# New issue orders for all engines of a cross-attention and FP4 feed-forward kernel, and unused TensorE products in the last steps

### What is the reference?

```python
attended = softmax(q @ k.T / 4 - (1 - mask) * 10000) @ v      # q: layernorm(x), k = v: context
x = x + attended @ W_o
def fp4(x):                       # blocks of 16 along the last axis
    scale = max(abs(block)) / 6   # at least 1e-12
    return nearest(GRID, abs(x / scale)) * sign(x) * scale
z = layernorm(x)
h = silu(fp4(z) @ fp4(w_gate).T) * (fp4(z) @ fp4(w_up).T)     # 704 columns
x = x + fp4(h) @ fp4(w_down).T
```

### What was edited?

All pieces stay what they were. Their order changes in `first_steps`, `step` and `last_steps` of every engine's program and in the lists of the rings; the branches `if s == 99`, which never ran, are gone. A new piece `fill(n)` issues n TensorE products of 512 columns into a bank that is not read any more. It is called 13 times in the `last_steps` of TensorE, for 44 products in all. In the ramp there are 20 calls of `warm` before and after.

The diff, cut to the start of the loads, of the maxima and of GpSimd's list, and to TensorE's end:

```diff
             def first_steps():                       # SyncE
+                x_load(of[0])
+                x_load(of[1])
                 load_ctx(of[0])
                 mask_load()
-                x_load(of[0])
-                x_load(of[1])
                 gate_or_up_load(0)
...
             def first_steps():                       # GpSimd
+                zero_q(0)
+                rstd1_of(of[0])
+                values(of[0])
+                normalize_q(of[0])
                 zero_q(1)
-                rstd1_of(of[0])
-                normalize_q(of[0])
-                values(of[0])
                 rstd1_of(of[1])
...
             def first_steps():                       # VectorE
                 statistics1(of[0])
-                k_lo(of[0])
                 moments1_of(of[0])
...
                 q_lo(of[0])
+                inverse(w_quant(0))
+                k_lo(of[0])
...
+            def fill(n):                             # TensorE
+
+                wide = ident_r[:, :].unsqueeze(1).to_broadcast([P, 4, P])
+                for _ in range(n):
+                    nc.tensor.matmul(TR.banks[0][:, :], ident_r[:, :], wide, start=True, stop=True)
...
                 for i in range(0, 2):                # TensorE, end of last_steps
                     project(of[7], i)
                 h_transposes(of[5], 1, 0)
                 gate_up(of[6], 1, 0)
+                fill(2)
                 h_transposes(of[5], 1, 1)
+                fill(6)
+                gate_up(of[6], 1, 1)
+                fill(3)
                 down(of[5], 1)
-                gate_up(of[6], 1, 1)
+                gate_up(of[6], 1, 2)
                 h_transposes(of[6], 0, 0)
-                gate_up(of[6], 1, 2)
-                h_transposes(of[6], 0, 1)
+                fill(5)
                 z_last_transposes(0)
                 z_last_transposes(1)
+                h_transposes(of[6], 0, 1)
+                fill(4)
                 down(of[6], 0)
                 for i in range(0, 3):
                     gate_up(of[7], 0, i)
-                for i in range(0, 2):
-                    h_transposes(of[6], 1, i)
-                for i in range(0, 3):
+                h_transposes(of[6], 1, 0)
+                fill(1)
+                gate_up(of[7], 1, 0)
+                h_transposes(of[6], 1, 1)
+                fill(5)
+                for i in range(1, 3):
                     gate_up(of[7], 1, i)
+                fill(1)
                 down(of[6], 1)
-                for i in range(0, 2):
-                    h_transposes(of[7], 0, i)
+                fill(1)
+                h_transposes(of[7], 0, 0)
+                fill(5)
+                h_transposes(of[7], 0, 1)
+                fill(5)
                 down(of[7], 0)
+                fill(1)
                 for i in range(0, 2):
                     h_transposes(of[7], 1, i)
+                fill(5)
                 down(of[7], 1)
```

More of the change, by code:

```diff
@@ L59 @@
[L59 to L66, removed]
+SCORES_FIRST = [*uses(0, "scores", range(0, 10)), (0, "max_t", 0), *uses(0, "scores", range(10, 16)),
+    *uses(1, "scores", range(0, 2)), (0, "max_t", 1), *uses(1, "scores", range(2, 11)), (1, "max_t", 0),
+    *uses(1, "scores", range(11, 16)), (1, "max_t", 1), *uses(2, "scores", range(0, 9)), (2, "max_t", 0),
+    *uses(2, "scores", range(9, 15))]
@@ L68 @@
     (0, "w_gate", 3)]
[L69 to L76, removed]
+FFN_USES = [(5, "down", 0), *uses(4, "gate", range(0, 3)), *uses(5, "h_t", range(2, 4)), (4, "gate", 3),
+    (4, "w_down", 2), (5, "down", 1), *uses(4, "gate", range(4, 6)), *uses(4, "h_t", range(0, 2))]
@@ L1005, in last_steps @@
+                run(out_of_values, at[2], 1)
+                run(max_rows, at[1], 0)
+                run(exp, at[2], 12)
+                run(z_mag, at[3])
+                run(tanh, at[4], 1, 1)
+                for hd in range(13, 15):
+                    run(exp, at[2], hd)
+                run(up_out, at[4], 1, 1)
+                run(tanh, at[4], 1, 2)
             def last_steps():
                 exp(of[5], 15)
-                up_out(of[3], 1, 1)
-                tanh(of[3], 1, 2)
+                exp(of[6], 0)
@@ L1041, in last_steps @@
+                up_out(of[4], 1, 0)
+                for hd in range(11, 13):
+                    exp(of[6], hd)
+                z_mag(of[5])
+                tanh(of[4], 1, 1)
+                h_mag(of[4], 0)
                 up_out(of[4], 1, 1)
-                exp(of[6], 10)
+                out_of_values(of[6], 1)
                 tanh(of[4], 1, 2)
-                exp(of[6], 11)
-                out_of_values(of[6], 1)
+                maxima_out(of[7], 0)
                 up_out(of[4], 1, 2)
+                out_of_values(of[6], 2)
@@ L1079, in last_steps @@
                 h_mag(of[5], 0)
-                out_of_values(of[7], 0)
+                exp(of[7], 9)
+                for i in range(0, 2):
+                    out_of_values(of[7], i)
                 tanh(of[5], 1, 0)
                 up_out(of[5], 1, 0)
-                for hd in range(8, 11):
+                exp(of[7], 10)
+                tanh(of[5], 1, 1)
+                z_mag(of[6])
+                for hd in range(11, 15):
                     exp(of[7], hd)
-                tanh(of[5], 1, 1)
@@ L1129, in last_steps @@
                 up_out(of[7], 0, 2)
-                for i in range(0, 2):
-                    h_hi(of[6], 1, i)
+                h_hi(of[6], 1, 0)
                 tanh(of[7], 1, 0)
                 up_out(of[7], 1, 0)
+                h_hi(of[6], 1, 1)
                 magnitudes(h_last(0, 0))
@@ L1425, in first_steps @@
                 maxima_lo(of[1], 0)
+                moments1_of(of[3])
+                for hd in range(9, 11):
+                    maximum(of[1], hd)
+                minus(w_quant(1))
+                w_lo(0, 1)
+                maximum(of[1], 11)
+                w_lo(0, 2)
+                for hd in range(12, 14):
+                    maximum(of[1], hd)
+                invert(of[0], 0)
+                divide(of[0], 0)
+                invert(of[0], 1)
+                maximum(of[1], 14)
@@ L1449, in first_steps @@
-                variance1(of[3])
-                statistics2(of[0])
-                for hd in range(0, 2):
-                    maximum(of[2], hd)
-                moments2_of(of[0])
-                w_lo(1, 3)
-                variance2(of[0])
-                maximum(of[2], 2)
-                k_lo(of[3])
-                maximum(of[2], 3)
+                add_attention(of[0], 0)
+                w_lo(1, 1)
+                add_attention(of[0], 1)
+                for hd in range(0, 4):
+                    maximum(of[2], hd)
@@ L1459, in first_steps @@
+                statistics2(of[0])
+                moments2_of(of[0])
+                maximum(of[2], 4)
+                variance2(of[0])
+                maximum(of[2], 5)
+                k_lo(of[3])
+                for hd in range(6, 8):
+                    maximum(of[2], hd)
+                maxima_hi(of[2], 0)
+                w_lo(1, 2)
+                maximum(of[2], 8)
+                maxima_lo(of[2], 0)
                 z_largest(of[0])
                 of_z(scale)(of[0])
-                for hd in range(4, 7):
-                    maximum(of[2], hd)
+                q_lo(of[3])
@@ L1508, in step @@
+                run(gated, at[4], 0, 2)
+                run(add_attention, at[3], 0)
+                run(maximum, at[1], 3)
+                run(add_attention, at[3], 1)
                 run(variance1, at[0])
-                run(add_attention, at[3], 0)
-                run(maximum, at[1], 1)
-                run(gated, at[4], 0, 2)
-                run(maximum, at[1], 2)
+                for hd in range(4, 6):
+                    run(maximum, at[1], hd)
+                run(statistics2, at[3])
@@ L1524, in step @@
+                run(of_h(scale), at[4], 0)
+                for hd in range(6, 8):
+                    run(maximum, at[1], hd)
+                run(k_lo, at[0])
+                run(of_h(inverse), at[4], 0)
+                run(maxima_hi, at[1], 0)
+                run(h_lo, at[5], 1, 1)
                 run(z_largest, at[3])
-                run(maximum, at[1], 5)
+                run(maximum, at[1], 8)
+                run(gated, at[4], 1, 0)
+                run(maxima_lo, at[1], 0)
                 run(of_z(scale), at[3])
+                run(maximum, at[1], 9)
@@ L2058, in first_steps @@
-                scores_less_max(of[0], 8)
-                scores(of[1], 6)
-                for hd in range(9, 12):
-                    scores_less_max(of[0], hd)
-                scores(of[1], 7)
-                scores_less_max(of[0], 12)
-                scores(of[1], 8)
-                values(of[0], 1)
-                scores_less_max(of[0], 13)
+                for hd in range(5, 7):
+                    scores(of[1], hd)
+                for hd in range(8, 10):
```

(138 more changed lines are left out.)

1090 lines of the change are left out of this document (448 added, 642 removed).

### What does the profiler show before the change?

How to read it: one execution, slowest core, us unless ns; L and a number is a source line. 1 busy time by engine, 2 the same in 40 slices (tenths; PEclk the granted TensorE clock), 3 DMA queues, 4 the chain that set the end, 5 groups by cost and what they waited for, 6 DMA issues and landing times.

```text
span 321.3 us, 6227 instructions
## 1 busy us (share of the span) xinstructions
PE 291.2 (91%) x2100; PEld 240.0 (75%) x2100; DVE 275.0 (86%) x628; ACT 180.1 (56%) x385; POOL 156.1 (49%) x186
## 2 busy tenths in 40 slices
PE   3899599998999999999999999799999999688764
PEld 2787496776796798889888987687878778476564
DVE  7897987999979999999999998977895777886782
ACT  8370167856658746765575658465266764333521
POOL 7529503333155518353844465452633481874660
PEclk9999857999999999999999999999999999989989
DMA  6996441435624461364155213700000010010000
GB/s 206 335 242 224 150 137 67 131 76 196 160 43 137 153 131 35 111 192 98 36 180 166 53 36 104 199 18 16 2 18 3 3 35 0 1 35 16 1 18 33
DMA packets 31311, 30.51 MB, mean 95 GB/s; under 512 B 2336, under 2 KB 31016, under 8 KB 31280
## 3 DMA queue, kind: packets, MB, share of 16 engines
q1 hardware_dynamic: 30992, 29.85, 32.0%
q10 hardware_dynamic: 288, 0.26, 0.3%
HBM read 19.34 MB, written 10.50 MB: 93 GB/s over the span
## 4 chain that ended last, share of the span: by engine, by line
PE 72%; DVE 16%; issue 4%; ACT 3%; POOL 2%; DMA 1%; SPq 0%; ACTq 0%; DVEq 0%
PE ffn_bank L1946 15%; PE ffn_bank L1975 11%; PE scoresT_bank L1855 10%; PE scores_bank L1834 10%; PE mix_bank L1873 9%; PE ffn_bank L1822 5%; PE mix_bank L1910 4%; DVE neg_max L1221 4%; PE mix_bank L1815 3%; PE ffn_bank L1960 2%; PE mix_bank L1886 2%; DVE hT_lo L1349 1%; DVE h_small L1271 1%; DVE max_parts L1231 1%; DMA x_all<-in_x 1%
## 5 line engine op out<-in xcount | busy, mean ns | idle before, releaser
L1221 DVE TENSOR_REDUCE neg_max<-scores_bank 128x2 f32<-128x512 f32 x128 | 85.4, 682 | 7.7 <-PE scores_bank L1834 6.9
L787 ACT ACTIVATE probs<-scoresT_bank 128x512 f32<-128x512 f32 x128 | 74.7, 600 | 27.0 <-PE scoresT_bank L1855 21.4
L1834 PE MATMUL scores_bank<-kT,qT 98*128 98x256 f32 x256 | 56.8, 317 | 2.1 <-DVE neg_max L1221 1.7
L1855 PE MATMUL scoresT_bank<-qT,kT 100*128 100x256 f32 x256 | 55.8, 311 | 0.6 <-ACT probs L787 0.6
L1834 PEld LDWEIGHTS scores_bank<-kT,qT 98*128 98x128 f32 x256 | 41.8, 201 | 10.6 <-DVE neg_max L1221 5.4
L1855 PEld LDWEIGHTS scoresT_bank<-qT,kT 100*128 100x128 f32 x256 | 41.0, 197 | 9.5 <-issue 4.9
L594 POOL TENSOR_TENSOR h<-h,h_abs 128x256 f32<-128x256 f32 (+1 forms) x48 | 34.5, 726 | 23.8 <-DVE h L1342 23.4
L1946 PE MATMUL ffn_bank<-wgu_hi,zT_hi 128*128 128x512 f32 (+1 forms) x96 | 38.1, 397 | 4.9 <-DVE h L1342 2.2
L580 POOL TENSOR_TENSOR h<-h,h_small 128x704 f32<-128x704 f32 (+2 forms) x18 | 23.7, 1321 | 28.6 <-DVE h L1297 28.6
L574 POOL TENSOR_TENSOR h<-h,h_small 128x704 f32<-128x704 f32 (+2 forms) x18 | 22.5, 1256 | 30.6 <-DVE h_small L1281 28.9
L839 ACT ACTIVATE h<-ffn_bank 128x256 f32<-128x256 f32 (+1 forms) x48 | 17.5, 365 | 34.5 <-PE ffn_bank L1946 34.1
(11 more groups left out here) (108 smaller groups left out, 619.2 us busy)
## 6 DMA issues: line engine op xcount, KB each, us to landing
kT<-key_terms SPq DMA_DIRECT2D x24, 256.0 KB
qT<-query_terms SPq DMA_DIRECT2D x48, 128.0 KB, 3.0
ctx_in<-in_ctx SPq DMA_DIRECT2D x8, 256.0 KB, 3.7
x_all<-in_x SPq DMA_DIRECT2D x8, 256.0 KB, 3.9
key_terms<-k_lo SPq DMA_DIRECT2D x8, 256.0 KB, 3.4
key_terms<-k_hi SPq DMA_DIRECT2D x8, 256.0 KB, 2.4
query_terms<-q_lo SPq DMA_DIRECT2D x8, 256.0 KB, 2.9
query_terms<-q_hi SPq DMA_DIRECT2D x8, 256.0 KB, 3.1
```

What stands on the lines that cost most here:

```text
L787: nc.scalar.activation(probs[:, hd % PROBS, :, :].rearrange("p t i -> p (t i)"), bank[:, :], ACT.Exp).then_inc(free, 1)
L1221: nc.vector.tensor_reduce(neg_max[:, :, hd], bank[:, :].rearrange("p (t j) -> p t j", j=S), AX.X, ALU.max, negate=True).then_inc(free, 1)
L1834: mm = nc.tensor.matmul(bank[:, t * S:(t + 1) * S], qT[b.odd][0:K_MAX, hd, t * P:(t + 1) * P], kT[b.odd][0:K_MAX, hd // 2, :], start=True, ...
L1855: mm = nc.tensor.matmul(bank[:, t * S:(t + 1) * S], kT[b.odd][0:K_EXP, hd // 2, t * P:(t + 1) * P], qT[b.odd][0:K_EXP, hd, :], start=True, ...
```

### What were the times without the change?

| | before |
|---|---|
| median of 3 runs | 322.1 us (322.04 to 323.11) |
| profiled execution, time | 323.13 us |
| profiled execution, span | 321.3 us |
| mean granted TensorE clock | 0.968 |
| TensorE busy | 291.2 us (91%) |
| VectorE busy | 275.0 us (86%) |
| ScalarE busy | 180.1 us (56%) |
| GpSimd busy | 156.1 us (49%) |
| chain that ended last | TensorE 72%, VectorE 16%, issue 4%, ScalarE 3%, GpSimd 2%, DMA 1% |

### Did it help?

New time over old: 1.0087, so slower.

| | before | after |
|---|---|---|
| median of 10 runs each, side by side | 322.05 us (320.41 to 323.50) | 325.09 us (321.53 to 327.20) |
| profiled execution, time | 323.13 us | 326.03 us |
| profiled execution, span | 321.3 us | 324.2 us |
| mean granted TensorE clock | 0.968 | 0.974 |

The ratio is 1.0087 with a 95% interval of 1.0058 to 1.0116: the change makes the kernel 0.9% slower. A ratio here leaves out executions more than 1.5% above the fastest of their kernel, so it isn't the quotient of the two medians.

A forecast was written before the change was run, and what follows sets the result against it. The prediction took TensorE as nearly always busy from about 80 to 200 us, leaving only the ramp and last 50 us to change. Sum: 322.1 - 3.2 + 0.7 = 319.6 us, range 315.5 to 324.0 us.

The forecast's parts named there:

- the orders of VectorE and ScalarE in the last steps change at many places; from the rows I can see neither a gain nor a loss: Last steps: the changed orders of VectorE and ScalarE were given no term in the sum.
- about 324 us as the worst case: Ramp or tail: four engines' new orders fit worse, one more wait like the 3.73 us cast; slower had chance 0.22.
- If they hold the clock, they give back 1.7 + 1.5 = 3.2 us.: Last 50 us: unused products in TensorE's waits keep the clock up, so two late down projections save 3.2 us.
- I take 0.7 us back for that: Last 50 us: five or six unused products take 1.2 to 1.4 us, longer than some waits; 0.7 us added.
- I count that as nothing: Ramp: x loads earlier, but GpSimd copies values before normalizing queries and k_lo follows q_lo; no net change.
- The new order gives it the same products there, so I expect nothing from that part.: Middle, about 80 to 200 us: TensorE busy 39.3 to 39.8 us of every 40 at full clock; no change.

### Why was the prediction wrong?

The prediction was 319.6 us (315.5 to 324.0), faster with a chance of 0.55. Measured were 325.09 us against 322.05 us, slower by 0.87%.

**The main cause.** The new order loses its time in the last 70 us, above all between the attention of batch 6 and that of batch 7. There the kernel before needs 23.5 us, on a chain of TensorE work alone, and the kernel after 27.2 us, on a chain of which 15 us run through GpSimd, VectorE and ScalarE. TensorE was idle for 0.07 us of this stretch before and 2.07 us after; about 1 us more is work that the new order moved into it. Kernels without the unused products show that the order of the last 70 us carries the result. With the new order all the way the kernel took 324.98 us against 321.63 us (ratio 1.0043, 0.9997 to 1.0089). With the old order from batch 6's second projection on, it took 320.86 us against 321.87 us (ratio 0.9946, 0.9914 to 0.9978). With the new order from there on, the old kernel took 326.53 us against 321.87 us (ratio 1.0119, 1.0073 to 1.0166). So the earlier part of the change is worth about half a per cent, and the last 70 us lose more than that. A share of the unused products isn't excluded: the ratios with them (1.0087) and without them (1.0043) have intervals that overlap.

**The step that failed: "the orders of VectorE and ScalarE in the last steps change at many places; from the rows I can see neither a gain nor a loss".** A change that couldn't be read was entered as zero in the sum, and so were the new orders of TensorE and GpSimd there, with about 324 us as the worst case. It was the largest term: +3.7 us in this one stretch of the two profiled executions, about 2.7 us of it, by my estimate, without the moved work. The lists could have been read against the chain. In the kernel before TensorE was busy for 24.58 of the 24.70 us from 250 on, so next to nothing could be won there, and everything that makes it wait is loss:

- the new ScalarE list puts the magnitudes of z of batch 6, a piece at the end of a chain over GpSimd and VectorE, ahead of the exponentials 11 to 14 of batch 7, as before, but the copy `up_out(of[5], 1, 1)`, which stood ahead of them all, now comes behind the four
- the new TensorE list issues the scores for exponentials 13 and 14, and the values behind them, ahead of the down projection of batch 4; before, its 18 products (2.39 us) stood in front of these and covered the wait
- the new GpSimd list puts the last step of quantizing h of batch 5 behind three products that wait for ScalarE's copies

That each of the three has its share is argued from the lists and the chain, not shown. What was tried: without the unused products, the old order of GpSimd alone in this stretch (325.29 us against 321.11 us, stretch 28.6 us), and the old order of the other three alone (327.94 us against 321.11 us, stretch 29.5 us). Neither gave the time back; only all four engines' old order together did, kept to the end of the kernel (320.86 us against 321.87 us, stretch 25.2 us with 1 us of moved work in it). Which pair of pieces begins the loss stays open.

**"If they hold the clock, they give back 1.7 + 1.5 = 3.2 us."** That was the gain that two down projections, slowed by a granted clock of 0.57 and 0.61, would bring at full clock. The clock did hold: 1.00 in both stretches, and in the kernel after no late down projection on the chain took more than 2.39 us, where two had taken 3.86 and 3.66. The time came in part and was lost again. With the unused products alone in the old order the kernel took 321.42 us against 321.63 us (ratio 1.0007, 0.9973 to 1.0040), which excludes a gain of 3.2 us or 1.0%. In its trace the two lengths with the slow down projections shrank by 1.1 us together, and the other three behind batch 7's attention grew by 1.6 us. In the new order it was alike: without the unused products one down projection on the chain ran at half clock, in 3.89 us instead of 2.39, and the length around it was 1.5 us longer, but the two behind it were 1.4 us shorter. The first slow down projection was on the chain only because it was slow. Made shorter in the kernel with the unused products alone, it stepped aside for VectorE, which was quantizing the next piece until 283 us. In the trace before this could be seen: the chain came to this down projection from VectorE (`h_small`, `z_small`, `h`), and VectorE was busy for 3.97 of the 4 us from 280.

The Trainium skill, TensorE: Matmul & The Clock Gate, section "Part 1: The HAM clock gate", has a clock of two levels that rests at 1.2 GHz and is released to 2.4 GHz by activity; the trace agrees, since its records of the granted clock hold 0.5 and 1.0 alone, and it stayed at 1.0 once the waits were filled. The same page's table of terms reckons the penalty as the throttled time times one half. By that estimate the two late stretches at half clock, 3.4 us each, would have cost 3.4 us; with the unused products alone 1.1 us of it came back where the slow down projections had stood, and nothing was left of it at the end.

**"I take 0.7 us back for that"**, for unused products that outlast a wait. The sign was right and the size too small. The chain of the kernel after holds 5.1 us of them. With them alone in the old order the chain holds 4.4 us, the length with 2.1 us of these grew by 1.0 us, and the part from batch 7's attention to the end took 45.43 us instead of 44.96. A wait that is filled to its length by an old trace becomes a delay wherever the data come earlier.

**"I count that as nothing"**, for the ramp. The ramp gained 3.05 us in the two profiled executions, and in six further kernels with the new ramp the add of batch 0 came between 60.7 and 62.4 us, against 66.5 us in two with the old one. Part of it is the cast of the maxima, which took 3.73 us beside GpSimd's work and takes 0.17 us now. The Trainium skill, SBUF — State Buffer, section "SBUF: two separate sides", says that a VectorE instruction in a two-port mode and a GpSimd instruction use a shared pair of ports under an exclusive lock: the one that starts first has it for its whole length, and the other is blocked. The trace agrees that the cast was blocked, and doesn't show its mode: it stood through the rest of one GpSimd instruction and three more, and ended 0.04 us behind the last.

**"The new order gives it the same products there, so I expect nothing from that part."** This was said of the middle, where TensorE is 98% to 99% busy. It was nearly right, and yet two full steps took 31.2 us each instead of 30.5 and 30.6. Between the adds of batches 0 and 4 it was 1.7 us in all, with three pieces of scores in it that the old order issues later.

### What carries over to other kernels?

A changed order of four in-order engines can't be entered as zero because it can't be read: look at the stretch where the bottleneck engine has no idle time, since a new order can hardly win there, and check which of its waits depend on a chain over other engines. Before a slow instruction on the chain is priced at what it would gain, look at what ended last beside it; if another engine was busy to within a microsecond of the same point, most of the gain goes there. To find where a reordering wins or loses, cut both traces at the same instructions, count the pieces between the cuts, since a new order also moves work across them, and exchange the orders at a cut where hardly a piece has to move; exchanging one engine alone mixes two orders that don't fit. And a difference of nothing between two totals can be a gain and a loss: shorter lengths show both.

### What did the runs show of the hardware?

- Filling TensorE's waits with unused products kept its granted clock at 1.00 through the last 45 us in both kernels that did it, where it had fallen to half for 3.4 us twice.
- How long the clock stays low in the ramp varies between executions by far more than I had expected: 13.7 us (from 37.8 us on) in the profiled execution of the kernel before, and 3.4 us in the two other kernels with the old ramp. In the kernel after it was 17.1 us in two parts, and in six others with the new ramp 3.4 to 6.8 us. The add of batch 0 moved with it, by 2.1 us with the old ramp and by 3.2 to 4.9 us with the new one.
- A small VectorE cast of 128x16 took 3.73 us beside GpSimd and 0.17 us apart from it, and a GpSimd product of 128x704 took 1.36 us in the kernel after and 1.77 us where VectorE worked beside it.
